# Two buffers for the split latent keys, their product moved ahead of the rotary scores, and the vector engine's order changed to match

**Profiler page.** How to read it: one execution, slowest core, us unless ns; L and a number is a source line. 1 busy time by engine, 2 the same in 40 slices (tenths; PEclk the granted TensorE clock), 3 DMA queues, 4 the chain that set the end, 5 groups by cost and what they waited for, 6 DMA issues and landing times. The chain is left out here.

```text
span 1291.6 us, 25536 instructions
## 1 busy us (share of the span) xinstructions
PE 1227.7 (95%) x8066; PEld 983.2 (76%) x8066; DVE 993.0 (77%) x2649; ACT 816.4 (63%) x1691; POOL 779.2 (60%) x607
## 2 busy tenths in 40 slices
PE   6999967899999999999999999879999997899998
PEld 5777746799999999999999998667788785444444
DVE  6656646877777777787777777399999997888885
ACT  5533327877787787777777876334555455566665
POOL 5223338988878878888788786045555454344342
PEclk9999988999999999999999999889999999999999
DMA  7526775444444444444444444341111110000000
GB/s 268 205 97 225 250 232 173 151 139 140 149 140 142 150 135 150 145 135 152 140 145 148 135 153 156 127 151 50 49 49 49 53 45 1 9 25 24 24 16 33
DMA packets 109448, 153.77 MB, mean 119 GB/s; under 512 B 8912, under 2 KB 83024, under 8 KB 107344
## 3 DMA queue, kind: packets, MB, share of 16 engines
q1 hardware_dynamic: 109392, 153.05, 36.5%
HBM read 119.46 MB, written 33.55 MB: 118 GB/s over the span
## 5 line engine op out<-in xcount | busy, mean ns | idle before, releaser
L1201 PE MATMUL ps<-wvo,yt 128*128 128x512 f32 x768 | 216.8, 408 | 2.0 <-DVE yt L948 2.0
L874 POOL TENSOR_TENSOR stage<-stage,rinv 128x1024 f32<-128x1024 f32 x64 | 121.3, 1895 | 95.5 <-ACT stage L1057 88.2
L1049 ACT ACTIVATE stage<-stage,nb 128x257 f32<-128x257 f32 x256 | 127.5, 500 | 71.7 <-DVE nb L962 71.7
L1201 PEld LDWEIGHTS ps<-wvo,yt 128*128 128x128 f32 x768 | 132.8, 190 | 21.8 <-DVE yt L948 2.6
L1649 PE MATMUL s_ps<-self_wqkv,s_xnt 128*128 128x512 f32 x576 | 144.3, 405 | 3.1 <-ACT s_xnt L1563 1.8
L857 POOL TENSOR_TENSOR queries_or_context<-cx,queries_or_context 128x1028 fp32r<-128x1028 f32 x63 | 138.5, 2198 | 0.1
L1649 PEld LDWEIGHTS s_ps<-self_wqkv,s_xnt 128*128 128x128 f32 x576 | 107.6, 191 | 30.2 <-ACT self_wqkv L1620 1.8
L1158 PE MATMUL ps<-kvt,qn 128*128 128x256 f32 x768 | 124.7, 285 | 2.5 <-POOL qn L868 2.5
L1158 PEld LDWEIGHTS ps<-kvt,qn 128*128 128x128 f32 x768 | 109.8, 191 | 8.6 <-POOL qn L868 3.3
L1134 PE MATMUL ps<-queries_or_context,wkvc 128*128 128x258 f32 x768 | 104.8, 287 | 10.6 <-PEq L318 10.6
L1797 POOL TENSOR_TENSOR f_hq<-f_h,negmagic 128x2048 bf16<-128x2048 f32 x15 | 54.0, 3598 | 96.9 <-ACT f_h L1898 96.9
(11 more groups left out here) (226 smaller groups left out, 3146.6 us busy)
## 6 DMA issues: line engine op xcount, KB each, us to landing
cx<-in_ctxT SPq DMA_DIRECT2D x64, 514.0 KB, 4.1
qn_d<-stage SPq DMA_DIRECT2D x8, 2048.0 KB, 6.4
stage<-qn_d SPq DMA_DIRECT2D x128, 128.0 KB, 2.3
stage<-qr_d SPq DMA_DIRECT2D x128, 128.0 KB, 2.7
stage<-in_Wffn SPq DMA_DIRECT2D x64, 192.0 KB, 2.8
stage<-in_Wffn SPq DMA_DIRECT2D x16, 768.0 KB, 4.6
qr_d<-ln_buf SPq DMA_DIRECT2D x32, 256.0 KB, 4.5
ln_buf<-in_x SPq DMA_DIRECT2D x16, 256.0 KB, 5.7
```

Source lines behind the costliest of these rows:

```text
L874: pool.tensor_tensor(pr[:, u, :, 0:LM], pr[:, u, :, 0:LM], rinv[:, u, :].rearrange("p (a b) -> p a b", b=1).to_broadcast([P, 4, LM]), ALU. ...
L1049: last = act.activation(pr[:, u, g, :], pr[:, u, g, :], ACT.Exp, bias=nb[:, u, g:g + 1], scale=-1.0, accum_out=rsum[:, u, g:g + 1])
L1201: last = pe.matmul(CB, yt[:, ty, b, k, :], wvo[:, a, head(k), :], start=(k + i == 0), stop=(k == H - 1 and i == 2))
```

**Starting point.**

| what | value |
|---|---|
| median of 3 runs | 1293.56 us (1293.0 to 1294.42) |
| the profiled execution: its time, its span | 1293.35 us, 1291.6 us |
| TensorE, vector, scalar, GpSimd busy, share of the span | 95%, 77%, 63%, 60% |
| TensorE, vector, scalar, GpSimd busy in the 100 us from 600 to 700 | 100.00, 78.47, 78.70, 82.76 us |
| granted TensorE clock, whole span; 600 to 700 us | 0.985; 1.00 |
| scalar engine idle ahead of the exponentials (L1049), 400 to 860 us, until the vector engine's bias is there | 51.1 us in 42 waits |
| scalar engine idle ahead of the copy of the turned keys (L1062), same stretch | 18.6 us in 42 waits |
| TensorE's weight load idle ahead of the rotary keys' product (L1144), same stretch | 3.8 us, 126 matmuls |

**Computes.**

```python
kv_c = kv @ W_kvc                                   # 257 x 128 latent keys of one item
q_c = q @ W_dq
q_nope, q_rope = q_c @ W_uq, rope(q_c @ W_qr)       # 16 heads, 128 + 64
k_nope, v = kv_c @ W_uk, kv_c @ W_uv
k_rope = rope(kv_c @ W_kr)
scores = (q_nope . k_nope + q_rope . k_rope) * scale
good = (k_ids <= seg_id) & (k_ids >= seg_id - 8)
attn = softmax(where(good, scores, -1e30))
x = x + (attn @ v) @ W_o
```

**Change tried.** The split latent keys `kvt` get a second buffer, chosen by the slot's parity. TensorE computes the latent keys of item n+1 ahead of the rotary scores of n and no longer behind them. The vector engine splits them at once, between `weight_sum` and `masked_scores` of slot n, and no longer at the head of slot n+1. Its `inverse` (the reciprocal of the row sums of n-1) comes behind `rotary_keys` and no longer ahead of it. No operation is added or removed.

```diff
-    kvt = sb("kvt", [P, 2, LK + 1], F32R)
+    kvt2 = sb("kvt", [P, 2, 2, LK + 1], F32R)
...
             def _(dve):
-                def latent_keys(n, j):
+                def latent_keys(n, j, u):
+                    kvt = kvt2[:, u]
                     dve.wait_ge(kv_done, n + 1)
...
                         if s == 7 and not lastp:
                             window_centres(p + 1)
-                        latent_keys(n, j)
+                        rotary_keys(n)
                         if one:
                             inverse(n - 1, 1 - u)
-                        rotary_keys(n)
                         if three:
                             tile, jb = back_tile(t, j)
                             out_low(n - 3, tile, (s // 4 + (0 if j == 3 else 1)) % 2, jb)
...
                         weight_sum(p, n, s)
+                        if not (lastp and s == 7):
+                            latent_keys(n + 1, (j + 1) % 4, 1 - u)
                         masked_scores(n, u)
...
                 dve.memset(krot_lo[0:R, :].bitcast(F32), 0.0)
+                latent_keys(0, 0, 0)
                 pair(0)
...
-                def rotary_keys(n):
+                def rotary_keys(n, u):
+                    kvt = kvt2[:, u]
                     pe.wait_ge(kvh_s, n + 1)
...
-                def turn_keys(n):
+                def turn_keys(n, u):
+                    kvt = kvt2[:, u]
...
-                        pe.matmul(S[:, g, :], qn[:, u, a, g * P:(g + 1) * P], kvt[:, b, 0:LM], start=(i == 0), stop=False)
+                        pe.matmul(S[:, g, :], qn[:, u, a, g * P:(g + 1) * P], kvt2[:, u, b, 0:LM], start=(i == 0), stop=False)
...
                             out_product(t - 2, two_tiles, SECOND[j], SECOND[j] + 2)
+                        if not (lastp and s == 7):
+                            latent_keys(n + 1, 1 - u)
                         rotary_scores_wait(n)
                         for g in (0, 2):
                             rotary_scores(u, g)
                             latent_scores(u, g + 1)
                             rotary_scores(u, g + 1).then_inc(s_done, 1)
-                        if not (lastp and s == 7):
-                            latent_keys(n + 1, 1 - u)
                         if two:
                             values(n - 2, (s - 2) % 4)
```

More of the change, by code:

```diff
@@ L988, in pair @@
                         three = not (isinstance(p, int) and n < 3)
-                        if s == 7 and not (isinstance(p, int) and p == PAIRS - 1):
+                        lastp = isinstance(p, int) and p == PAIRS - 1
+                        if s == 7 and not lastp:
                             window_centres(p + 1)
-                        latent_keys(n, j)
+                        rotary_keys(n)
                         if one:
                             inverse(n - 1, 1 - u)
-                        rotary_keys(n)
                         if three:
@@ L1213, in pair @@
                         two_tiles = s // 4
-                        rotary_keys(n)
+                        rotary_keys(n, u)
                         for i in range(2):
@@ L1221, in pair @@
                             if i == 0:
-                                turn_keys(n)
+                                turn_keys(n, u)
                         latent_scores_wait(n)
```

**Outcome.** Run time went up by 2.0%.

| | median, us | runs |
|---|---|---|
| before | 1293.99 | 1293.0 to 1294.94, 4 runs |
| after | 1319.43 | 1317.08 to 1320.84, 4 runs |
| ratio | 1.0195 | 95% interval 1.0181 to 1.0209 |

What follows compares the result with a forecast made beforehand. TensorE was taken to bound the key stage at 9.61 us a slot; ring terms summing to 9.64 us, 9.80 with hand-overs, exceeded it by about 0.19, costing 11 us over some 60 slots: 1304 us, between 1289 and 1318.

Steps and rivals of the forecast that it cites:

- a loss of 11 us: Key stage: the ring is about 0.19 us longer than TensorE's slot of 9.61, over some 60 slots; slower by over 0.2%: 0.64.
- the first claim: Key stage: the change neither removes nor adds work; what it moves is the masking, which comes later.
- The ring: Slot to slot: later masking delays exponentials, output copy and key copy, for which TensorE's transposes wait; 9.80 us against 9.61.
- The sum of 9.64: Exponentials 1.99, output copy 0.67, key copy 0.59, transposes to latent product 1.86, that product to split's end 2.78, masking to exponentials 1.75.
- The hand-overs: Four hand-overs between and on the engines, estimated at 0.04 us each, bringing 9.64 us to 9.80.
- the 0.4 us for the first half of the transposes: TensorE: estimated part of the 2.26 us from the transposes' start to the latent keys' product's place, leaving 1.86.
- taking the split off the path: TensorE does not wait visibly at the rotary keys' product, so removing the split ahead of it gives almost nothing.
- the other case that the prediction named: TensorE loses about 0.1 us a slot behind the split; 6 us come off, 1287 us; faster by over 0.2%: 0.19.

**Why the prediction was wrong.**

**What made the change slower.** The kernel went from 1293.99 to 1319.43 us. The main cause is where the vector engine's slot loop lies in its program: the change puts one more key split (five instructions net) ahead of the loop, and from then on the engine stands 4.4 to 5.5 us at each of the loop's five backward jumps. The slots after the jumps take 12.1 to 13.3 us and not 9.5, 16.5 us together. This is shown from both sides. Five idle memsets added ahead of the loop of the old kernel, order untouched, brought it to 1314.73 us with gaps of 3.5 to 3.8 us at the same five jumps, and instruction packets went from 25 to 50; 80 of them left it at 1294.73 us. In the changed kernel 80 of them removed the gaps and brought it to 1301.18 us.

The Trainium skill, page "Runtime: NRT & Kernel Launch", section "Instruction fetch mechanics", says that most engines hold 512 instructions, as two blocks of 256, and that "A taken branch whose target isn't in the current 2-page window forces a DMA fetch of the target page before execution can continue". The runs agree: the loop begins at the engine's instruction 427 in both kernels with gaps, at 422, 502 or 507 in those without, and the gaps go together with 25 more instruction packets. An estimate from that page's block size: a loop of 284 instructions can lie in two blocks or in three, and a border between instructions 706 and 710 would put only the one that begins at 427 into three. Where the borders really lie in this program no run shows.

**Direction and total.** The forecast was 1304 us, between 1289 and 1318, for a loss of 11 us. The direction held; the loss was 25.4 us, and the sum had no term for the jump. The step that failed was the first claim, that the change neither removes nor adds work and so costs only by its order: code moved ahead of a loop moves the loop, and that alone was 18 us (1319.43 us, and 1301.18 with the 80 memsets ahead of the loop). The rest, 7.8 us over the 1293.37 of the kernel before beside it, is near the forecast 11, but that is luck: the ring that the forecast was summed from cost nothing in ordinary slots, and the slots that did get longer are those with a residual and the first few of the stage.

**The ring from slot to slot.** The second step that failed: the prediction had the later masking delay the exponentials, the output copy and the key copy, until TensorE's transposes wait for that copy in every slot, a ring of 9.80 us against TensorE's 9.61. The chain did move as said: the exponentials waited 2.18 us for the masking and not 1.11. But ordinary slots stayed at 9.60 us. TensorE waited for the key copy in the five slots upset by a jump, and 0.5 to 1.1 us in the slots of items 3 to 6, where it does not yet have all its output products to do; those of items 3 to 5, with waits for GpSimd too, took 27.3 us together and not 26.6. The mis-sized terms are the durations and hand-overs. Operations on one engine overlap in the records: the output copy is listed with 0.67 us, but the next copy started 0.57 us after it; the key copy took 0.57 us and not 0.59; the first masking started 0.08 us before the split's record ended. The sum of 9.64 shrinks to 1.99 + 0.57 + 0.57 + 1.86 + (631.30 - 628.58) + 1.75 = 9.46 us. The hand-overs, estimated at 0.04 us each for four of them, lie in distances from start to start already, all but the one from the key copy to the transposes; it is 0.05 us, for where TensorE did wait for the copy, it went on 0.62 us after the copy's start. So the ring is about 9.51 us, with the 0.4 us for the first half of the transposes still an estimate. A ring with 0.1 us of slack costs nothing; the prediction took away that slack by adding full durations.

**Where the later exponentials did cost.** In one slot of four the vector engine also adds a residual that frees the bank of the output product. It stands behind the low half of the output, which waits for the scalar engine's output copy and so for the exponentials. With the change TensorE, done with its transposes, has to wait for it:

```profile
616.68 0.68 DVE L970 TENSOR_TENSOR xres<-ps,xres 128x512 f32<-128x512 f32 x1
...
617.51 1.63 PE L1207 MATMUL ps<-wvo,yt 128*128 128x512 f32 x6 [0.31 <-DVE xres L970]
```

14 such slots take 10.12 us and not 9.68, 6.2 us together. With the residual moved ahead of that wait they take 9.69 to 9.82, but the whole kernel gained only 2.2 us. The prediction did not look at these slots, since the slot that it was worked out from has no residual.

**No gain.** It said that taking the split off the path gives almost nothing, since TensorE was not seen waiting there. That held: the slots of the loop without a residual take 9.57 to 9.62 us with the gaps gone, and 9.51 to 9.68 before, 9.60 on average in both. With 80 memsets, the residual moved ahead and the first slot in the old order the kernel is at 1296.63 us, not under 1293. So nothing is seen of the other case that the prediction named, that TensorE loses a hidden 0.1 us a slot before the change and the time falls to 1287 us.

**What to carry to other kernels.**

Moving one step of a software pipeline into the prologue lengthens the code ahead of the loop. For a loop of a few hundred instructions, as the 284 here, compare the count of instruction packets and look for "issue" gaps at the backward jump, and try some idle instructions ahead of the loop before judging the new order. Read a slot of every kind, not one: the slot with one operation more is where a later input is first felt. When a ring of dependencies is summed, take the distances from start to start; full durations overstate it.

**What the runs showed of the hardware.**

- Five instructions more ahead of a vector-engine loop of 284 instructions made the engine stand 3.5 to 3.8 us at each backward jump, 21 us of the whole for five jumps; with 80 more instructions there was no gap. The changed kernel, its loop five instructions later too, stood 4.4 to 5.5 us at each (16.5 us in five slots), and 80 more instructions removed that gap.
- The sign in the page is the row of the instruction queue: 50 packets and 0.41 MB with the gaps, 25 to 27 and 0.20 to 0.21 MB without, in all seven profiles.
- TensorE's slot loop has 593 instructions in the built program and showed no "issue" gap at its jumps in any of these kernels; why it is spared was not tried.
- In the slot of item 2 the granted clock from 213 to 222 us was 0.62 in two of the changed kernels' profiles and 1.00 in the other two, in all four with a wait of TensorE of 2.6 us; the slot took 11.65 and 12.31 us against 10.50 and 10.51. One profile of each kernel does not tell why the clock fell in those two.
